# The second layer's routing chains taken in turns on VectorE, and ScalarE's copies in another order

**Trace summary.** One profiled execution on the slowest core, in us unless ns is written; L12 is line 12 of the kernel. 1 busy time (PEld: TensorE's weight loads), 2 busy tenths in 40 slices (PEclk: granted clock), 3 DMA queues, 4 the chain that ended last, 5 costly groups with the idle time before them and its releaser, 6 DMA issues. The chain is left out here.

```text
span 567.0 us, 17308 instructions
## 1 busy us (share of the span) xinstructions
PE 482.8 (85%) x5987; PEld 321.5 (57%) x5987; DVE 418.5 (74%) x1505; ACT 339.6 (60%) x867; POOL 305.8 (54%) x361
## 2 busy tenths in 40 slices
PE   6278898998998999989889988988886899998990
PEld 5135344454444444444444455755654899998980
DVE  6688578788788787977788337899879476665662
ACT  2172587777776777767667765656545255554550
POOL 6680754625836548367120102467777477776762
PEclk9565899999999999999999999999988999999995
DMA  3857138175482663835801115311113233555434
GB/s 88 200 137 130 42 95 170 32 177 107 131 156 65 160 125 102 167 75 128 156 22 40 40 40 183 144 49 43 39 52 95 68 104 105 151 168 157 143 85 134
DMA packets 51381, 61.00 MB, mean 108 GB/s; under 512 B 10001, under 2 KB 42133, under 8 KB 49696
## 3 DMA queue, kind: packets, MB, share of 16 engines
q1 hardware_dynamic: 45824, 50.26, 37.2%
q0 software_dynamic: 4320, 8.47, 4.4%
q10 hardware_dynamic: 1152, 1.18, 0.7%
HBM read 31.68 MB, written 28.39 MB: 106 GB/s over the span
## 5 line engine op out<-in xcount | busy, mean ns | idle before, releaser
L721 DVE CUSTOM_DVE_ANT_0 A<-A,band 128x320 f32<-128x320 f32 x256 | 123.4, 498 | 28.0 <-PE A L904 27.8
L904 PE MATMUL A<-Ks,Qs 48*64 48x320 bf16 (+2 forms) x1024 | 111.3, 301 | 18.3 <-DVE mneg L721 10.7
L942 PE MATMUL SB<-Qs,Ks 50*64 50x320 bf16 (+2 forms) x1024 | 123.1, 292 | 3.6 <-ACT Pb L563 2.9
L566 ACT ACTIVATE Pb<-SB 128x320 f32<-128x320 f32 x256 | 96.3, 441 | 37.1 <-PE SB L956 35.6
L904 PEld LDWEIGHTS A<-Ks,Qs 48*64 48x64 bf16 x1024 | 46.5, 108 | 93.1 <-DVE mneg L721 40.5
L716 DVE TENSOR_REDUCE mneg<-A 128x2 f32<-128x384 f32 (+1 forms) x128 | 79.5, 621 | 25.9 <-PE A L912 25.7
L1838 POOL DMA_INDIRECT results<-y,xt x71 | 74.2, 1045 | 37.1 <-issue 25.2
L969 PE MATMUL PV<-Pb,Va 128*32 128x320 f32 (+2 forms) x1024 | 86.1, 408 | 5.5 <-ACT Pb L563 4.5
L563 ACT ACTIVATE Pb<-SB 128x384 f32<-128x384 f32 (+1 forms) x128 | 66.2, 546 | 39.2 <-PE SB L956 39.0
L1289 POOL DMA_INDIRECT expert_rows<-pay,pos x64 | 62.2, 973 | 49.5 <-DVE pay L1472 30.9
L956 PE MATMUL SB<-ends,ident 64*64 64x128 bf16 x768 | 83.2, 219 | 0.0
(11 more groups left out here) (268 smaller groups left out, 926.2 us busy)
## 6 DMA issues: line engine op xcount, KB each, us to landing
Qs<-parts_dram SPq DMA_DIRECT2D x14, 384.0 KB, 5.8
Ks<-parts_dram SPq DMA_DIRECT2D x14, 384.0 KB, 9.3
xt<-expert_rows SPq DMA_DIRECT2D x71, 65.0 KB, 1.9
yb<-results SPq DMA_DIRECT2D x7, 512.0 KB
parts_dram<-qp SPq DMA_DIRECT2D x16, 192.0 KB, 2.8
parts_dram<-kp SPq DMA_DIRECT2D x14, 192.0 KB, 2.8
xb<-in_x SPq DMA_DIRECT2D x8, 256.0 KB, 3.2
parts_dram<-qp SPq DMA_DIRECT2D x16, 128.0 KB, 2.7
```

The source lines that it names most:

```text
L566: act.activation(Pb[:, group % 4, c, 0:w], bank[:, 0:w], ACT.Exp).then_inc(act_exp, 1)
L721: nc.vector.tensor_tensor_reduce(bank[:, 0:w], bank[:, 0:w], band[:, skip:skip + w], -1.0, 3e38, ALU.add, ALU.min, mneg[:, step % 2, first ...
L904: mm = nc.tensor.matmul(bank[out:out + HP, at:at + w], Qs[b % RING][rows, a, HP * sub:HP * sub + HP], Ks[b % RING][rows, a, lo:lo + w], st ...
L942: nc.tensor.matmul(out[r0:r0 + HP, at:at + w], Ks[b % RING][rows, a, HP * sub:HP * sub + HP], Qs[b % RING][rows, a, lo:lo + w], start=not ...
```

**Old kernel.**

- time, median of 3: 565.38 us
- profiled execution: its own time: 568.74 us
- its span: 567.0 us
- granted TensorE clock, mean: 0.947
- PE busy: 482.8 us (85%)
- DVE busy: 418.5 us (74%)
- ACT busy: 339.6 us (60%)
- POOL busy: 305.8 us (54%)
- loop of the second layer: its output matmuls (L1716): 353.9 to 440.9 us

**Reference program.**

```python
x = L0_attn_x                                   # (8, 512, 128)
xn = _layernorm(x)
x = x + window_attention(xn, ...) + quantized_matmul(xn, ...)      # first layer
xn = _layernorm(x)                              # second layer, where the change acts
# attention, one head, softmax over the queries:
q, k, v = xn @ Wq.T + bq, xn @ Wk.T + bk, xn @ Wv.T + bv
attn = softmax(einsum('bqd,bkd->bqk', q, k) / n, axis=1)
a = einsum('bqk,bkd->bqd', attn, v) / n         # n = sqrt(128)
# mixture of experts: 8 experts, the best 2 of each token
r = rms_norm(xn, norm_scale)
scores_topk, idx = top_k(r @ w_router.T, 2)
weights = softmax(scores_topk)
up = moe_linear(r, idx, w_up)                   # row i times W[idx[i]]
u, gate = split(up, 2)
down = moe_linear(u * silu(gate), idx, w_down)
x = x + a + sum(down * weights, axis=-2) + xn   # the experts' skip is xn
```

**Change tried.** VectorE: for blocks 1 to 6 a new function `routes` holds `route_b(g)`, the values' copy, the norm's four rows and `route_a(g+1)` with their instructions in turns; each wait on a chain's own semaphore stands behind an instruction of another chain. Blocks 0 and 7 keep the old functions. ScalarE: the copy of the transposes `evac_xnT(g + 2)` now stands in pass g, behind `scale_up(g)` and ahead of the payload copies `rows_of(g + 1)`; before, it stood at the head of pass g+1, behind them. The copy waits for the k copy (`act_k`), which reads the same buffer.

```diff
@@ -1307,6 +1307,7 @@
     def act_part(act):
         def evac_xnT(g):
             act.wait_ge(pe_xnT, g + 1)
+            act.wait_ge(act_k, g)
             act.activation(xnT[:], XV, ACT.Copy).then_inc(act_xnT, 1)
 
         def evac_q(g, pg):
@@ -1361,8 +1362,8 @@
                 p, last = g % 2, g == NB - 1
                 if last or g == 0:
                     gate_exp(g)
-                if not last:
-                    evac_xnT(g + 1)
+                if g == 0:
+                    evac_xnT(1)
                 for kt in range(NT):
                     act.wait_ge(dve_max, NT * g + kt + 1)
                     act.wait_ge(pe_out, g)
@@ -1374,8 +1375,11 @@
                     if g > 0:
                         gate_exp(g)
                     evac_k(g + 1, 1 - p)
+                scale_up(g)
+                if g + 2 < NB:
+                    evac_xnT(g + 2)
+                if not last:
                     rows_of(g + 1, 1 - p, (g + 1) // 2)
-                scale_up(g)
             after["act"](act)
 
         return {"tail": tail, "tail_rows": tail_rows, "run": run}
@@ -1393,13 +1397,19 @@
                 dve.wait_ge(dve_bn, NT * g + i + 1)
                 nc.vector.bn_aggr(mv[:, g, i, :], stats[:, i, :]).then_inc(dve_ag, 1)
 
-        def norm_of(g):
+        def norm_ready(g):
             dve.wait_ge(pool_roots, NROOT * g + 2)
             if g > 2:
                 dve.wait_ge(act_pay2, g - 2)
+
+        def norm_row(g, i):
+            nc.vector.tensor_scalar(xn[g % 3][:, i, :], xall[:, g, i, :], mv[:, g, i, 0:1],
+                                    inv[:, 0, g, i:i + 1], ALU.subtract, ALU.mult).then_inc(dve_xn, 1)
+
+        def norm_of(g):
+            norm_ready(g)
             for i in range(NT):
-                nc.vector.tensor_scalar(xn[g % 3][:, i, :], xall[:, g, i, :], mv[:, g, i, 0:1],
-                                        inv[:, 0, g, i:i + 1], ALU.subtract, ALU.mult).then_inc(dve_xn, 1)
+                norm_row(g, i)
 
         def evac_v(g, pg):
             dve.wait_ge(pe_v, g + 1)
@@ -1470,6 +1480,64 @@
                 dest[:].rearrange("p (i k) -> p i k", k=TOPK)))
             step(nc.vector.reciprocal(pay[p][:, 0, :, P], den[:]))
             step(nc.vector.tensor_tensor(pay[p][:, 1, :, P], em[:], pay[p][:, 0, :, P], ALU.mult), False)
+
+        def routes(g, p):
+
+            n, o = g + 1, 1 - p
+            ra, rb = RA * n, RB * g + 1
+
+            dve.wait_ge(pe_v, n + 1)
+            dve.wait_ge(pool_roots, NROOT * (n + 1))
+            nc.vector.tensor_tensor(sc[:].rearrange("p (b i) e -> p b i e", b=2), blocks[:, :, :, P:P + NE],
+                                    inv[:, 1, n, :].rearrange("p (b i) -> p b i", b=2).unsqueeze(3)
+                                    .to_broadcast([P, 2, 2, NE]), ALU.mult).then_inc(dve_ra, 1)
+            dve.wait_ge(act_pay2, g + 1)
+            dve.wait_ge(dve_rb, rb)
+            nc.vector.tensor_tensor(prod[:], oh[p][:], Re[:].unsqueeze(2).to_broadcast([P, NT, TOPK, NE]), ALU.mult)\
+                .then_inc(dve_rb, 1)
+            evac_v(n, o)
+            dve.wait_ge(dve_ra, ra + 1)
+            for i in range(NT):
+                nc.vector.max(mx[:, i, :], sc[:, i, :]).then_inc(dve_ra, 1)
+            dve.wait_ge(dve_rb, rb + 1)
+            nc.vector.tensor_reduce(posf[:], prod[:], AX.X, ALU.add).then_inc(dve_rb, 1)
+            if g + 2 < NB:
+                norm_ready(g + 2)
+                norm_row(g + 2, 0)
+            dve.wait_ge(dve_ra, ra + 1 + NT)
+            for i in range(NT):
+                nc.vector.max_index(ix[:, i, :], mx[:, i, :], sc[:, i, :]).then_inc(dve_ra, 1)
+            dve.wait_ge(dve_rb, rb + 2)
+            nc.vector.tensor_copy(pos[p][:], posf[:]).then_inc(dve_rb, 1)
+            nc.vector.tensor_reduce(msum[:], M[p][:].rearrange("p i e -> p e i"), AX.X, ALU.add).then_inc(dve_rb, 1)
+            if g + 2 < NB:
+                norm_row(g + 2, 1)
+            dve.wait_ge(dve_ra, ra + 1 + 2 * NT)
+            nc.vector.tensor_copy(ixf[:], ix[:]).then_inc(dve_ra, 1)
+            dve.wait_ge(dve_rb, rb + 4)
+            nc.vector.tensor_tensor(S[o][:], S[p][:], msum[:], ALU.add).then_inc(dve_rb, 1)
+            nc.vector.tensor_scalar(dest[:], dest[:], float(TOPK * NT), None, ALU.add).then_inc(dve_rb, 1)
+            if g + 2 < NB:
+                norm_row(g + 2, 2)
+            dve.wait_ge(dve_ra, ra + 2 + 2 * NT)
+            nc.vector.tensor_tensor(oh[o][:], iota8[:].unsqueeze(1).unsqueeze(1).to_broadcast([P, NT, TOPK, NE]),
+                                    ixf[:, :, 0:TOPK].unsqueeze(3).to_broadcast([P, NT, TOPK, NE]), ALU.is_equal)\
+                .then_inc(dve_ra, 1)
+            dve.wait_ge(act_em, n)
+            nc.vector.tensor_scalar(den[:], em[:], 1.0, None, ALU.add).then_inc(dve_rb, 1)
+            if g + 2 < NB:
+                norm_row(g + 2, 3)
+            dve.wait_ge(dve_rb, rb + 6)
+            nc.vector.tensor_copy(
+                pay[p][:, :, :, P + 1].bitcast(I32).rearrange("p k i -> p i k"),
+                dest[:].rearrange("p (i k) -> p i k", k=TOPK)).then_inc(dve_rb, 1)
+            dve.wait_ge(dve_rb, rb + 7)
+            nc.vector.reciprocal(pay[p][:, 0, :, P], den[:]).then_inc(dve_rb, 1)
+            dve.wait_ge(dve_ra, ra + 3 + 2 * NT)
+            nc.vector.tensor_tensor(M[o][:], oh[o][:, :, 0, :], oh[o][:, :, 1, :], ALU.add).then_inc(dve_ra, 1)
+            dve.wait_ge(dve_rb, rb + 9)
+            nc.vector.tensor_tensor(pay[p][:, 1, :, P], em[:], pay[p][:, 0, :, P], ALU.mult).then_inc(dve_rb, 1)
+            nc.vector.tensor_tensor(dm[:], mx[:, :, 1], mx[:, :, 0], ALU.subtract).then_inc(dve_ra, 1)
 
         def even_wk():
 
@@ -1611,13 +1679,12 @@
                         .then_inc(dve_vs, 1)
                 if last:
                     tables()
+                elif ranks_first:
+                    evac_v(g + 1, o)
+                    norm_of(g + 2)
+                    route_a(g + 1, o)
                 else:
-                    if not ranks_first:
-                        route_b(g, p)
-                    evac_v(g + 1, o)
-                    if g + 2 < NB:
-                        norm_of(g + 2)
-                    route_a(g + 1, o)
+                    routes(g, p)
                 dve.wait_ge(pe_out, g + 1)
                 nc.vector.tensor_tensor(x2b[:, g * NT:(g + 1) * NT, :], OU[:].rearrange("p (i d) -> p i d", i=NT),
                                         xn[g % 3][:], ALU.add).then_inc(dve_out, 1)
```

**Effect.** Slower: a run takes 0.56% more time than it did.

The changed kernel takes 569.38 us (median of 16 runs, 565.77 to 573.26) where the kernel before takes 565.11 us (16 runs, 563.96 to 568.84). The ratio is 1.0056, interval 1.0034 to 1.0077: slower by 3.2 us, between 1.9 and 4.4. (The ratio isn't the quotient of the two medians, which are 4.3 us apart.) One execution of a kernel differs from another by more than that, and the execution profiled of the kernel before was a long one (568.74 us), so its span (567.0 us) and the one of after (567.7 us) are 0.7 us apart only. The traces are therefore compared from one event on, the start of scatter 0, whose release the change doesn't touch: 350.05 us before, 349.67 us after. Scatter 0 stands for block 0's eight indirect DMAs, scatter 1 for block 1's, and so on; a scatter starts with the first of its eight.

What follows compares the result with a forecast made beforehand. Where the change acts, GpSimd's gapless queue of scatters was taken as the limit. 565.4 us plus 2.8 for the late scatter 2, less a few tenths from shorter last stretches, gave 567.9 us, range 565.6 to 569.6.

Steps and rivals of the forecast that it cites:

- Main cause: GpSimd's scatter queue: the payload column moves from 1.90 to about 4.3 us after the stretch's start, releasing scatters 1 and 2 late.
- Size of the release's delay: Scatters 1 and 2 on GpSimd: scatter 1 starts 2.4 us later, scatter 2 2.8 us later.
- the forecast's rival: Copies don't hold exponentials up, early blocks gain VectorE's 1.1 us, scatter 2 comes earlier: about 563.5 us; chance of faster 0.13.
- VectorE's shorter stretch buys nothing: VectorE's routing stretch shrinks from 5.49 to 4.4 us, but the gain falls into ScalarE's wait for landings.
- The few tenths that the shorter last stretches were to give back: At the end of the loop, shorter last VectorE stretches may return a few tenths of a us.
- the scatters' term: GpSimd's queue: scatter 2 starts at about 380.3 against 377.50, 2.8 us later, with no slack behind to win it back.

**Why the prediction was right, and what it missed.**

The prediction was 567.9 us with a range of 565.6 to 569.6, 2.5 us above the time then known of the kernel before, and slower with a chance of 0.65. The kernel took 569.38 us, 1.0056 times the time before: 3.2 us slower, 1.9 to 4.4. A scatter is the eight indirect DMAs that send one block's payload; the times below that are said to be "behind scatter 0" are counted from the start of block 0's first, which the change doesn't touch. "The loop" is the second layer's loop up to the start of the last block's exponentials, 80.80 us behind scatter 0 before and 83.24 after: 2.44 us later.

**Main cause: right.** The kernel is slower mainly because VectorE's new order writes the payload column, which releases a scatter, 3.87 us after the start of its routing stretch instead of 1.90: the scatters of blocks 1 and 2 are released too late, and GpSimd's full queue never gives this back. That is what was forecast, and the runs show it. GpSimd waits 7.94 us for block 1's payload column instead of 5.96, the scatter starts 1.98 us later behind scatter 0, and the last block's payload copies start 2.00 us later. VectorE's new order alone made the kernel 1.0062 times slower (1.0032 to 1.0093). With the same alternating instructions, but the payload column 1.70 us after the stretch's start instead of 3.87, the kernel was at 1.0007 (0.997 to 1.0044), and the last exponentials started where they did before the change (80.72 us behind scatter 0, against 80.80). The measured times vary from run to run by more than the effect; counted from scatter 0, the traces don't: with the early column (the kernel before, ScalarE's new order alone, the alternating order with the column at 1.70 us) the last payload copies start 75.98 to 76.06 us behind scatter 0, with the late column (the full change, VectorE's new order alone, the full change with 26 matmuls added in a gap of TensorE) 78.06 to 78.08.

**Size of the release's delay: 2.4 us forecast for scatter 1, 1.98 measured; 2.8 forecast for scatter 2, 1.81 measured.** Two terms were too large. The payload column was put 4.3 us behind the start of VectorE's routing stretch; it came after 3.87. And ScalarE's payload copies ahead of the exponentials were to pass 0.4 us on to block 1's scaled values and so to block 2's stretch. The first exponential did start later (10.49 us behind scatter 0 instead of 9.75), but the last one by 0.16 us only, and the scaled values not at all (the first at 12.49 us both times): before, each exponential waited for its row maximum, one every 0.86 us; after, each found its maximum ready, and they ran one every 0.66 us. Block 2's stretch even started 0.17 us earlier (25.11 us behind scatter 0, against 25.28). (That scatter 3 and the last copies are 1.98 and 2.00 us late again comes for 0.14 us from GpSimd's root instructions ahead of scatter 3, which took 2.50 us instead of 2.36.) ScalarE's order alone left scatters 1 and 2 where they were, at 16.05 and 27.45 us. So the premise of the forecast's rival held, in which the copies hold nothing up; but what it built on that, a scatter released earlier by the shorter stretch, did not come, since the payload column had moved to the stretch's end.

**VectorE's shorter stretch buys nothing: right, but in blocks 1 and 2 for another reason.** 1.1 us were forecast, 1.5 measured (5.52 to 4.01 us). The forecast had them lost in ScalarE's wait for the scatters. In blocks 1 and 2 they are lost earlier, at TensorE: the scores come one every 0.86 us, the row maxima wait for them, and block 1's last one ends 22.45 us behind scatter 0, before 22.47.

**Missed: TensorE's clock.** The prediction had no term for it and took the end of the loop as unchanged but for the shift. With the transposes copied early, TensorE has the projections of block 7 behind it, idles 3.64 us before block 6's output matmuls, and these take 6.31 us instead of 3.73. They, and no longer the payload copies, then release the last block's routing. With ScalarE's order alone they were slow too (6.75 us), with VectorE's alone they weren't (3.84). With 26 matmuls added to keep TensorE busy in that gap they took 3.74 us and the last exponentials started 0.43 us earlier. So the loop's 2.44 us are 2.01 from the late scatters and 0.43 from the clock. (At the start of the last routing, 2.65 us late, it is 2.01 and 0.64; a copy of 0.39 us that took 0.18 in the full change gives 0.21 back.) The few tenths that the shorter last stretches were to give back didn't come: their end was TensorE's. That the sum fits the loop so well (2.5 us forecast, 2.44 in the loop) is in part luck: the scatters' term was too large by 0.8 us (2.8 against 2.0), the clock's 0.43 was left out, and the tenths taken off were never returned.

**What stays open.** The measured ratio is 3.2 us, with 1.9 to 4.4 as its interval; the last exponentials are late by 2.44 us and the first expert matmul behind them by 2.32. Whether the expert stage behind it adds something isn't shown: in the one execution profiled of each it took less time after the change than before (567.7 - 448.27 = 119.4 us against 567.0 - 446.33 = 120.7). Nor is the short stage between the last exponentials' start and the first expert matmul the same in each trace: 15.5 us before, 15.4 after, but 16.4 with ScalarE's order alone, 16.6 with VectorE's alone and 15.7 with the payload column early. A part is block 7's output matmuls in this stage: they take 5.47 us before and 5.46 after, but 5.82, 6.26 and 5.75 in the other three. Why they differ isn't shown. With ScalarE's order alone the first expert matmul is 1.85 us late, more than the interval of the time allows (up to +1.6), so one trace isn't enough to judge this stage.

**What to carry to other kernels.**

When chains are interleaved to hide stalls, order them by who waits for their result, and put work that nobody is waiting for (here the values' copy and the norm's rows) behind the instruction that feeds a saturated queue. A queue with no gaps between its items turns every microsecond of its first late start into a microsecond at the end, even if each later item is ready in time. And when work moves ahead of a wait, look at what it leaves behind on the other engines: an idle gap ahead of a long run of matmuls can cost more in clock than the move gains. Here ScalarE's order alone moved no scatter and started the last exponentials 0.90 us later.

**What the runs showed of the hardware.**

- An indirect DMA of 128 rows of 520 bytes holds GpSimd for 0.96 us, and the next starts 1.26 us after its start, in all seven traces; the first of a scatter can take longer (1.24 us in scatter 0, 1.10 behind the root instructions), and so can a single one in between (up to 1.14). The rows of those on the critical chain land 2.27 to 2.37 us after their start. The Trainium skill, "Perfetto Trace Analysis", section "DMA Instruction — SWDGE (GPSIMD)", says that such an instruction's reported end is the end of writing descriptors, not of moving data; the gap between 0.96 and 2.3 us agrees.
- Small VectorE instructions that don't wait for each other follow at 0.07 to 0.14 us (after the change `sc` starts at 363.55, `prod` at 363.64, the values' copy at 363.78; later `dest`'s copy into `pay` at 366.97 and the reciprocal at 367.04). Dependent ones with a wait between them followed at about 0.21 us (before the change the last three of the payload chain start at 365.23, 365.44 and 365.65).
- Nearly the same idle gap ahead of the same 32 matmuls, 3.4 to 3.7 us, gave 6.31 us for block 6 in the full change, 6.75 with ScalarE's order alone and 5.47 with the payload column early; with 2.32 us of it (only blocks 3 to 6 alternating) they still took 5.47. Block 5's, behind a gap of 3.16 us in the full change, took 3.84. I had not expected a gap of this size, on an engine otherwise busy, to change the critical chain. In VectorE's order alone block 5's matmuls took 6.16 us behind a gap of only 0.52 us, so the gap directly ahead isn't all that counts.
